# Keys of two batches in three rounded products, and weight halves made on VectorE, in a gated cross-attention layer with a soft mixture of experts

**Profiler page.** How to read it: one execution, slowest core, us unless ns; L and a number is a source line. 1 busy time by engine, 2 the same in 40 slices (tenths; PEclk the granted TensorE clock), 3 DMA queues, 4 the chain that set the end, 5 groups by cost and what they waited for, 6 DMA issues and landing times.

```text
span 319.9 us, 7810 instructions
## 1 busy us (share of the span) xinstructions
PE 303.8 (95%) x2779; PEld 267.3 (84%) x2779; DVE 209.5 (65%) x526; ACT 242.5 (76%) x891; POOL 125.9 (39%) x126
## 2 busy tenths in 40 slices
PE   7888998999999999999999999999999989899983
PEld 7776887888888988898889888988898877788883
DVE  2664578967687768776877688768646852784332
ACT  4489796878988888888888888888878876658340
POOL 1565776252544253425342534253425342011422
PEclk9999999999999999999999999999999999999998
DMA  6990000000000000000000000000000370000214
GB/s 178 304 318 6 1 0 2 3 0 2 0 3 4 0 2 3 0 2 0 4 2 0 3 0 2 2 2 2 0 2 1 85 181 0 2 2 2 68 66 133
DMA packets 10484, 11.11 MB, mean 35 GB/s; under 512 B 790, under 2 KB 9710, under 8 KB 10446
## 3 DMA queue, kind: packets, MB, share of 16 engines
q1 hardware_dynamic: 9646, 9.93, 10.9%
q0 software_dynamic: 240, 0.41, 0.4%
q10 hardware_dynamic: 560, 0.26, 0.3%
HBM read 8.51 MB, written 2.10 MB: 33 GB/s over the span
## 4 chain that ended last, share of the span: by engine, by line
PE 83%; DVE 6%; ACT 6%; issue 3%; POOL 1%; POOLq 0%; ACTq 0%
PE proj_ps L960 16%; PE y_ps L960 14%; PE scores_ps L1034 10%; PE probT_ps L1045 9%; PE attn_ps L1056 9%; PE misc_a L960 6%; PE proj_ps L1008 4%; PE scores_ps L960 3%; PE scores_ps L1173 2%; ACT prob L438 2%; PE misc_b L1105 2%; PE misc_b L1113 1%; PE misc_a L970 1%; PE proj_ps L1164 1%; PE misc_a L1084 1%
## 5 line engine op out<-in xcount | busy, mean ns | idle before, releaser
L305 POOL TENSOR_TENSOR prob<-prob,prob_rec 128x480 f32<-128x480 f32 x64 | 65.0, 1024 | 131.6 <-DVE prob_rec L730 131.6
L438 ACT ACTIVATE prob<-scores_ps,neg_max 128x120 f32<-128x120 f32 x256 | 88.1, 377 | 3.0 <-DVE neg_max L719 3.0
L438 ACT ACTIVATION_READ_ACCUMULATOR prob<-scores_ps,neg_max 128x1 f32 x256 | 57.6, 225 | 0.0
L719 DVE TENSOR_REDUCE neg_max<-scores_ps 128x8 f32<-128x960 f32 x32 | 36.9, 1152 | 16.4 <-PE scores_ps L1034 16.2
L394 ACT ACTIVATE probT<-probT_ps 120x512 f32<-120x512 f32 x64 | 38.4, 601 | 3.3 <-PE probT_ps L1045 3.2
L394 ACT ACTIVATE attn_h<-attn_ps 128x512 fp32r<-128x512 f32 x32 | 19.2, 599 | 27.8 <-PE attn_ps L1056 27.7
L1045 PE MATMUL probT_ps<-ident,prob 128*120 128x128 f32 x256 | 39.7, 278 | 0.0
L960 PE MATMUL proj_ps<-xT_h,wq_h 128*128 128x256 f32 x128 | 38.8, 303 | 0.9 <-ACT v_t L394 0.6
L960 PE MATMUL y_ps<-wo_h,attn_h 128*128 128x256 f32 x128 | 36.5, 285 | 2.3 <-DVE attn_l L659 2.0
L1034 PEld LDWEIGHTS scores_ps<-k_t,q_t 64*128 64x128 f32 x512 | 31.1, 187 | 8.0 <-issue 6.0
L1034 PE MATMUL scores_ps<-k_t,q_t 64*128 64x120 f32 x512 | 37.0, 284 | 0.8 <-DVE q_t L714 0.8
(11 more groups left out here) (213 smaller groups left out, 729.3 us busy)
## 6 DMA issues: line engine op xcount, KB each, us to landing
out_dram<-out_t SPq DMA_DIRECT2D x7, 256.0 KB, 2.1
x_all<-in_x_dram SPq DMA_DIRECT2D x1, 1536.0 KB, 12.6
slot_in<-in_L_xattn_Wo_dram SPq DMA_DIRECT2D x1, 1024.0 KB, 12.5
w_t<-in_L_ffn_w_dram SPq DMA_DIRECT2D x1, 1024.0 KB, 9.4
x_all<-in_x_dram SPq DMA_DIRECT2D x2, 256.0 KB, 5.6
wk<-in_L_xattn_Wk_dram SPq DMA_DIRECT2D x2, 256.0 KB, 6.4
slot_in<-in_L_xattn_Wq_dram SPq DMA_DIRECT2D x1, 512.0 KB, 7.1
mu_nt<-in_L_xattn_Wv_dram SPq DMA_DIRECT2D x1, 512.0 KB, 8.6
```

The source lines that it names most:

```text
L305: nc.gpsimd.tensor_tensor(pr, pr, prob_rec[:, i % 2, u, :, :].unsqueeze(3).broadcast_to([P, 2, NT, M]), ALU.mult).then_inc(prob_ready, 1)
L438: last = nc.scalar.activation(prob[:, i % 2, u, h, t, :], scores_ps[:, h, j:j + M], ACT.Exp, bias=neg_max[:, i % 2, h, u, t:t + 1], accum_ ...
L719: V.tensor_reduce(neg_max[:, i % 2, :, :, :].rearrange("p h u t -> p h (u t)"), scores_ps[:, :, 0:4 * M].rearrange("p h (j m) -> p h j m", ...
```

**Starting point.**

- time, median of 3 runs: 320.37 us (319.74 to 321.59)
- the profiled execution: its own time, its span: 321.71 us, 319.9 us
- TensorE (PE) matmuls busy: 303.8 us, 95%
- TensorE weight loads (PEld) busy, beside the matmuls: 267.3 us, 84%
- ScalarE (ACT) busy: 242.5 us, 76%
- VectorE (DVE) busy: 209.5 us, 65%
- GpSimd (POOL) busy: 125.9 us, 39%
- the chain that ended last: PE, DVE, ACT, issue: 83%, 6%, 6%, 3%
- granted TensorE clock, mean: 0.996 of full speed

**Reference program.**

```python
# x: (8, 256, 256), ctx: (8, 120, 128), float32; 16 heads of 64, INNER = 1024
qh = layernorm(x) @ Wq                        # (8, 256, 1024)
kh = ctx @ Wk                                 # (8, 120, 1024), the keys
vh = ctx @ Wv                                 # (8, 120, 1024)
p  = softmax(qh_h @ kh_h.T * 64 ** -0.5)      # for each batch and head
x  = x + tanh(g_xattn) * ((p @ vh) @ Wo + bo)
# then a soft mixture of 16 experts with 16 slots each:
logits = unit(xn) @ unit(mu)                  # xn = layernorm(x) * gamma + beta
dispatch, combine = softmax(logits, experts), softmax(logits, experts * slots)
slots  = dispatch.T @ xn
out    = x + tanh(g_ffn) * combine @ (gelu(slots @ w1 + b1) @ w2 + b2)
```

**Patch.** The keys of batches 0 and 1 are made as before. From batch 2 on, the keys of one duo are made for two batches at once, with 240 columns that hold both contexts, as three products of rounded halves. For that, the key weights are split into `wk_h` and `wk_l` on VectorE, in steps 2 and 3. The rounded halves of `wv` and of the first quarter of `wo` are made on VectorE in step 0, no longer on ScalarE. The steps at which keys and values are made follow a new schedule. `combT_h` and `combT_l` become two tiles each, so that `wk`, `ctx_all` and `mu_nt` can lie where the later halves come to lie.

```diff
-        def k_chunk(i):
-
-            c = (i + 3) // 2
-            return c if i % 2 == 1 and 0 <= c < ND // 2 else None
+        KEYS = [(b, (2 * j, 2 * j + 1)) for b in range(2) for j in range(2)]
+        KEYS += [(b, (d,)) for b in range(2, B, 2) for d in range(DUOS)]
+
+        def k_part(i):
+
+            if i < 5:
+                return (i + 3) // 2 if i in (-1, 1, 3) else None
+            b, d = divmod(i + 3, DUOS)
+            return KEYS.index((b, (d,))) if b % 2 == 0 and b < B else None
 
         def v_chunk(i):
-            c = (i + 2) // 2
-            return c if i % 2 == 0 and 0 <= c < ND // 2 else None
+            if i < 4:
+                return (i + 2) // 2 if i % 2 == 0 else None
+            q, d = divmod(i, DUOS)
+            if d == 0:
+                return 2 * q + q % 2
+            return 2 * q + d - 1 if q % 2 == 0 and d >= 2 else None
...
# ScalarE, step i
                 if i < ND - 1:
                     exps(i + 1, 1)
+                if k_part(i) is not None and v_chunk(i) is not None:
+                    k_copy(k_part(i))
...
                 if i == 0:
                     ctxT_copy(2)
-                    wv_high()
-                if 0 <= i < 4:
+                if 1 <= i < 4:
                     wo_high(i)
...
# VectorE
+            def wo_high0():
+                dve.wait_ge(wo_loaded, 16)
+                V.tensor_copy(wo_h[:, 0:2, :], wo_raw[:, 0:2, :]).then_inc(woh0_ready, 1)
+
+            def wv_high():
+                dve.wait_ge(wv_loaded, 16)
+                V.tensor_copy(wv_h[:, :], wv).then_inc(wvh_ready, 1)
+
+            def wk_high():
+                dve.wait_ge(wk0_loaded, 16)
+                dve.wait_ge(wk_loaded, 16)
+                V.tensor_copy(wk_h[:, :], wk[:, :]).then_inc(wkh_ready, 1)
+
+            def wk_low():
+                dve.wait_ge(wkh_ready, 1)
+                split(wk_l[:, :], wk[:, :], wk_h[:, :]).then_inc(wkl_ready, 1)
...
# VectorE, step i, at its end
                     V.tensor_scalar(bo_t[:, :], bo_t[:, :], tanhs[:, 0:1], None, ALU.mult).then_inc(bo_ready, 1)
+                if i == 0:
+                    wo_high0()
+                    wv_high()
+                if i == 2:
+                    wk_high()
+                if i == 3:
+                    wk_low()
                 if i == 1:
                     wv_low()
...
# TensorE
-            def project_k(c):
-
-                b, j = divmod(c, 2)
+            def project_k(n):
+
+                b, duos = KEYS[n]
                 pe.wait_ge(ctxT_ready, ctx_group(b) + 1)
-                for k in range(4):
-                    w = slice((4 * j + k) * P, (4 * j + k + 1) * P)
-                    last = nc.tensor.matmul((y_ps if c == 0 else proj_ps)[:, k * M:(k + 1) * M], wk[:, w], ctxT[:, b, :], start=True, stop=True)
+                if b < 2:
+                    for k in range(4):
+                        w = slice((2 * duos[0] + k) * P, (2 * duos[0] + k + 1) * P)
+                        last = nc.tensor.matmul((y_ps if n == 0 else proj_ps)[:, k * M:(k + 1) * M], wk[:, w], ctxT[:, b, :],
+                                                start=True, stop=True)
+                else:
+                    pe.wait_ge(wkl_ready, 1)
+                    pe.wait_ge(ctxTl_ready, ctx_group(b + 1))
+                    for u in range(2):
+                        w = slice((2 * duos[0] + u) * P, (2 * duos[0] + u + 1) * P)
+                        both = [t[:, b:b + 2, :].rearrange("p b m -> p (b m)") for t in (ctxT_h, ctxT_l)]
+                        last = product(proj_ps[:, 2 * u * M:2 * (u + 1) * M], [(wk_h[:, w], wk_l[:, w], both[0], both[1])])
                 last.then_inc(k_done, 1)
...
# TensorE, step i
                 if i >= 1:
                     output_projection(i - 1)
+                if k_part(i) is not None and v_chunk(i) is not None:
+                    pe.wait_ge(q_ready, i + 3)
+                    project_k(k_part(i))
                 if 0 <= i < ND:
                     transpose_prob(i, 1)
```

More of the change, by code:

```diff
@@ L81, in flamingo_layer @@
         mu_l = sb(top, "mu_l", [P, DC, ES], F32R)
-        combT_h = sb(top, "combT_h", [P, B, EC, N], F32R)
-        combT_l = sb(top, "combT_l", [P, B, EC, N], F32R)
+        combT_h0 = sb(top, "combT_h0", [P, B // 2, EC, N], F32R)
+        combT_l0 = sb(top, "combT_l0", [P, B // 2, EC, N], F32R)
         slot_in = sb(top, "slot_in", [P, DC, B, E, S])
@@ L121, in flamingo_layer, with comb_h, comb_l @@
         comb_rec = sb(top, "comb_rec", [P, NT])
+        with ExitStack() as early:
+            wk = sb(early, "wk", [P, INNER])
+            ctx_all = sb(early, "ctx_all", [M, B, KV])
+            mu_nt = sb(early, "mu_nt", [P, 5, ES])
+            wv = mu_nt[:, :, :].rearrange("p r e -> p (r e)")[:, 0:INNER]
+        combT_h1 = sb(top, "combT_h1", [P, B // 2, EC, N], F32R)
+        combT_l1 = sb(top, "combT_l1", [P, B // 2, EC, N], F32R)
+        def comb_h(b):
+            return (combT_h0, combT_h1)[2 * b // B][:, b % (B // 2), :, :]
+        def comb_l(b):
+            return (combT_l0, combT_l1)[2 * b // B][:, b % (B // 2), :, :]
         wq_raw = slot_in[:, :, :, :, :].rearrange("p c b e s -> p (c b e s)")[:, 0:DC * INNER]\
@@ L129, in flamingo_layer @@
             wq_l = sb(attention, "wq_l", [P, DC, INNER], F32R)
-            wk = sb(attention, "wk", [P, INNER])
+            wk_h = sb(attention, "wk_h", [P, INNER], F32R)
+            wk_l = sb(attention, "wk_l", [P, INNER], F32R)
             wv_h = sb(attention, "wv_h", [P, INNER], F32R)
             wv_l = sb(attention, "wv_l", [P, INNER], F32R)
-            ctx_all = sb(attention, "ctx_all", [M, B, KV])
             ctxT = sb(attention, "ctxT", [P, B, M])
@@ L140, in flamingo_layer @@
             q_t = sb(attention, "q_t", [P, 2, 2, N])
-            k_t = sb(attention, "k_t", [P, 2, 4, M])
+            k_t = sb(attention, "k_t", [P, DUOS, 2, 2, M])
             v_t = sb(attention, "v_t", [M, 2, 4, P])
@@ L148, in flamingo_layer @@
             mu_raw, mu_sq = comb, logit
-            mu_nt = sb(attention, "mu_nt", [P, 5, ES])
-            wv = mu_nt[:, :, :].rearrange("p r e -> p (r e)")[:, 0:INNER]
             ones = sb(attention, "ones", [P, P])
@@ L172, in flamingo_layer @@
         wqh_ready, wql_ready, wql_rest_ready = sem("wqh_ready"), sem("wql_ready"), sem("wql_rest_ready")
-        woh_ready, wol_ready = sem("woh_ready"), sem("wol_ready")
+        woh0_ready, woh_ready, wol_ready = sem("woh0_ready"), sem("woh_ready"), sem("wol_ready")
         musq_ready, munorm_done, muss_ready = sem("musq_ready"), sem("munorm_done"), sem("muss_ready")
@@ L186, in flamingo_layer @@
         v_done, v_ready = sem("v_done"), sem("v_ready")
+        wkh_ready, wkl_ready = sem("wkh_ready"), sem("wkl_ready")
         wvh_ready, wvl_ready, ctxTh_ready, ctxTl_ready = sem("wvh_ready"), sem("wvl_ready"), sem("ctxTh_ready"), sem("ctxTl_ready")
@@ L239, in comb_bank, with k_needed @@
             return y_ps if b == B - 2 else misc_b
-        def k_chunk(i):
-            c = (i + 3) // 2
-            return c if i % 2 == 1 and 0 <= c < ND // 2 else None
-        def v_chunk(i):
-            c = (i + 2) // 2
-            return c if i % 2 == 0 and 0 <= c < ND // 2 else None
+        KEYS = [(b, (2 * j, 2 * j + 1)) for b in range(2) for j in range(2)]
[5 more added lines that the diff above has]
+            return KEYS.index((b, (d,))) if b % 2 == 0 and b < B else None
+        def k_needed(i):
+            b, d = divmod(i, DUOS)
+            return KEYS.index((b, (d - d % 2, d - d % 2 + 1)) if b < 2 else (b - b % 2, (d,))) + 1
+        def v_chunk(i):
+            if i < 4:
[4 more added lines that the diff above has]
+            return 2 * q + d - 1 if q % 2 == 0 and d >= 2 else None
         block = top.enter_context(nc.Block())
@@ L331, in wo_low @@
             def wo_low(c):
-                pool.wait_ge(woh_ready, c + 1)
+                if c == 0:
+                    pool.wait_ge(woh0_ready, 1)
+                else:
+                    pool.wait_ge(woh_ready, c)
                 w = slice(2 * c, 2 * c + 2)
@@ L415, in ctxT_copy, with k_copy @@
                 copy(ctxT[:, first:last, :].rearrange("p b m -> p (b m)"), misc_b[:, 0:(last - first) * M]).then_inc(ctxT_ready, 1)
[L417 to L424, removed]
+            def k_copy(n):
+                b, duos = KEYS[n]
+                act.wait_ge(k_done, n + 1)
+                if b < 2:
+                    copy(k_t[:, duos[0]:duos[1] + 1, :, b, :],
+                         (y_ps if n == 0 else proj_ps)[:, 0:4 * M].rearrange("p (e u m) -> p e u m", e=2, u=2)).then_inc(k_ready, 1)
+                else:
+                    act.wait_ge(scores_done, DUOS * (b - 1) + duos[0] + 1)
+                    copy(k_t[:, duos[0], :, :, :].rearrange("p u b m -> p (u b m)"), proj_ps[:, 0:4 * M]).then_inc(k_ready, 1)
             def v_copy(c):
@@ L506, in combT_high @@
                 act.wait_ge(combT_done, b + 1)
```

(26 more changed lines are left out.)

**Forecast.** TensorE was taken to set the pace from about 55 us to the attention's end, ScalarE and VectorE before that. With 1.9 us lost early against 2.3 us saved, 0.4 us less, it forecast 320.0 us, range 317.8 to 322.3.

**After the run.** Run time stayed within half a per cent, up by 0.37%.

The changed kernel took 322.69 us (median of 11 runs, 320.66 to 323.79) against 320.98 us for the kernel before (median of 11, 319.74 to 321.84). The ratio is 1.0037, with a 95% interval from 1.0020 to 1.0054: slower, by about 1.2 us; the two medians lie 1.7 us apart.

What follows compares the result with a forecast made beforehand.

Steps and rivals of the forecast that it cites:

- Fewer, rounded products for the keys save 2.0 to 2.5 us: TensorE from batch 2 on: 12 sets of 8 records become 6 rounded ones, 0.67 to 0.71 us a set, not 0.88.
- The casts of wv and wo on VectorE lose 0.5 us in step 0: Step 0: ScalarE's chain loses 0.95 and 0.52 us, VectorE gains 0.7 and about 1.3 us; 0.5 us lost.
- The low half of wk in step 3 costs its own 1.2 us: Step 3, VectorE's chain through mu_nt to attn_l: the subtraction goes in ahead, at the 1.19 us it took for wv.
- Steps that ScalarE's copies pace hold up TensorE: Slower case: such steps eat the keys' saving while the 1.9 us stay, giving 322.3 us; slower by over 0.5%: 0.23.
- strongest way to slower: Keys and values meeting in one step, or steps paced by ScalarE's copies, hold up TensorE and eat the saving: 322.3 us.
- keys and values that meet in one step: Other form of the slower case: such steps hold up TensorE and eat the keys' saving, giving 322.3 us.
- The high half of wk in step 2 costs 0.2 us: Step 2: this work finds VectorE about half idle, so 0.2 us is counted as lost.
- A rounded product of 240 columns may run at the unrounded price, 341 us: Less likely case: at 0.44 us for 240 columns, 12 sets of keys on TensorE cost 21 us more.
- The output projection stands ahead of the second transposes already, so nothing moves there: Order of the output projection and second transposes: already as needed, so no gain or loss is counted.
- the early loss: Before about 55 us, in the chain over ScalarE and VectorE: 1.9 us lost in all through casts and halves of wk.

**Why the prediction was wrong.**

It forecast 320.0 us, 0.4 us faster, in a range of 317.8 to 322.3 us. The kernel took 322.69 us, against 320.98 us before; by the ratio it was 0.37% slower (1.0037, 1.0020 to 1.0054). The main cause: the saving on the keys, 2.4 us, came, and two losses that the change brings with it took more than that. The low half of wk on VectorE in step 3 made TensorE wait 1.23 us longer in step 4, after which TensorE's clock fell to half, which cost another 1.6 us; and the new schedule leaves three steps, 9, 17 and 25, without keys or values just where the next step waits for a chain over ScalarE and VectorE, which cost about 0.66 us each. In the traces, when TensorE begins the scores of the last duo, the changed kernel is 1.77 us behind: 2.84 us lost in step 4 and 1.98 us behind the light steps, against 2.36 us won on the keys, 0.54 us on the casts of wv and wo, and 0.15 us with which it was ahead from the start.

- **Fewer, rounded products for the keys save 2.0 to 2.5 us: right.** A set of keys took 0.68 us in 6 records after, 0.88 us in 8 before. A product of 240 columns took 0.113 us of that, one of 256 columns 0.119. With both losses taken away (the halves of wk one step earlier, the values of three steps made one step sooner), the kernel gained 2.36 us on the kernel before over the stretch in which these keys are made, and was faster by 0.65% in all (319.00 against 321.45 us).

- **The casts of wv and wo on VectorE lose 0.5 us in step 0: wrong, by the size of a term.** The forecast counted 0.7 us for the 512 elements of wo and 1.3 us for the 1024 of wv, by the mean of 0.70 us over eight casts of 512 elements. They took 0.42 and 0.69 us, 0.60 us of the chain, and ScalarE's 1.47 us went away; TensorE's step there became 0.54 us shorter and not longer. The mean misled: in the kernel before, the seven of those casts that ran beside GpSimd's products took 0.70 to 1.00 us, and the one that met none 0.43 us. The Trainium skill, "VectorE: DVE Perf Modes", section "The perf-mode tier table", puts a float32 copy between SBUF tiles in a faster class than a subtraction of two tiles; the trace agrees, with 0.69 us for a cast of 1024 elements against 1.19 us for a subtraction of as many.

- **The low half of wk in step 3 costs its own 1.2 us: the step that failed.** The forecast put that subtraction ahead of the work that TensorE waits for in step 4, and counted its duration alone. The wait did grow by 1.23 us, as forecast. Not in the forecast was what TensorE's clock does after it. TensorE had stood idle for 2.17 us (0.94 us before the change), was busy for 0.38 us between 52 and 54 us, and its granted clock then fell from 1.00 to 0.50 of full speed, the level of 1.2 GHz. The output projection, the two sets of transposes and the values behind the wait took 4.83 us in place of 3.24, 1.59 us more. With TensorE given unused matmuls during that wait, and VectorE as late as ever, the clock stayed full, the step was 1.60 us shorter and the kernel took 321.71 us, by the ratios 1.1 us less than the changed one. With that one subtraction put into the kernel before, and nothing else, the kernel lost 2.6 us (324.21 against 321.57), and the clock fell in the same way.

- **"Steps that ScalarE's copies pace hold up TensorE": named as the strongest way to slower, and left out of the sum.** The forecast counted the saving on the keys in full, wherever the schedule put the work that is left. The schedule gives steps 9, 17 and 25 neither keys nor values, and the steps behind them waited for the expert layer's chain over ScalarE and VectorE to the maxima and the attention's low half. With the values of the steps after put into these three, and nothing else changed, the kernel took 320.69 us, 2.1 us less than the changed one, and the two steps together took 14.95 us, down from 15.61. The steps that the values had left were then the empty ones, and lost nothing, so it matters which step is light. What paced TensorE was this chain, of which ScalarE's copies are only a part. What was expected of keys and values that meet in one step didn't show: steps 8, 16 and 24 hold both and took 8.3 us, 0.74 us more than before, for 0.68 us of keys more.

- **The high half of wk in step 2 costs 0.2 us: it cost nothing.** It took 1.80 us, but the step after it took 6.87 us as before.

- **A rounded product of 240 columns may run at the unrounded price, 341 us: it doesn't.** It took 0.113 us, not the 0.44 us of that price.

- **The output projection stands ahead of the second transposes already, so nothing moves there: right.** That order is the same in both kernels, and the cause lies elsewhere.

That the range was missed by only 0.4 us is no merit of the sum: it had the casts as a loss and left out two larger losses, and these errors are of opposite sign. The 322.3 us of the way to slower came near for another reason than it gave: there the saving on the keys was to be eaten up and the early loss to stay at 1.9 us.

Single executions of one kernel spread by up to 3 us (320.66 to 323.79 us for the changed one). In part that is the clock: nine of the eleven executions have a mean granted clock of 0.992 to 0.995 and took 321.84 us or more, and the two with 0.999 and 1.000 took 321.50 and 320.66 us. In part it may be the end of the kernel: behind the last VectorE instruction 2.9 to 4.6 us passed in the eight executions traced here. Open is why the clock falls in one execution and not in another. Moving the low half of wk to GpSimd restored step 4 (8.31 us) and yet gave 322.98 us, since GpSimd's 2.37 us held up VectorE in the step behind; three of its six executions also show a lower mean clock, 0.990 to 0.995.

**What to carry to other kernels.**

Work that is put on an engine with idle time on the whole costs what it delays in the place where it stands: 1.1 us of VectorE in one step cost 2.6 us, and with that work one step earlier steps 3 and 4 of the trace were 0.6 us longer than before the change. When TensorE's work is made cheaper or moved, look for the steps that become too short for the other engines' chain behind them, and put work that can be moved there; here the same values one step earlier were worth 2.1 us, though the step that they left was then empty. And if TensorE must wait, ask what its clock does afterwards.

**What the runs showed of the hardware.**

- The clock can cost more than the wait that brings it down: 1.23 us of longer wait were followed by a stretch at half clock that cost another 1.6 us. The length of the wait doesn't decide alone: TensorE was idle for 2.17 us ahead of the output projection and its clock fell, but in the traced execution with the subtraction on GpSimd it was idle for 2.47 us and the clock stayed at 1.00; after 1.63 us, with the halves of wk one step earlier and the values moved, it stayed too. And two of the eleven executions of the changed kernel have a mean clock too high for the fall.
- GpSimd and VectorE can shut each other out for whole instructions. A VectorE instruction on 2 elements a partition took 2.39 us instead of 0.17 beside a subtraction of GpSimd's of 2.37 us. Where a subtraction of each began within 0.02 us, one took its usual time and the other about 1.1 us more: 2.34 us on VectorE in one execution, 2.36 us on GpSimd in the other. What decided which of them came first isn't shown: by the traces GpSimd's began 0.02 us earlier in both. The cast of wk met the same GpSimd subtraction, and took 1.80 us where that of wv, as large, took 0.69.
- The end of the kernel, from the last VectorE instruction on, with the same last stores, took 2.90 us in one execution and 4.53 us in another; the difference is more than the 1.2 us that this change cost.
